# Level-0 cross attention: the place of the two-tiles-back fold in VectorE's step

## What was changed

`fold(i - 2, s)` moves behind `take_scores(i, s, 1, 1)` and `maxima(i, s, 1)` in VectorE's step. The instructions and the other engines' lists stay as they are.

```diff
                 copy_turned(i - 1, 1)
                 take_scores(i, s, 1, 0)
                 copy_turned(i - 1, 2)
-                fold(i - 2, s)
                 take_scores(i, s, 1, 1)
                 maxima(i, s, 1)
+                fold(i - 2, s)
                 copy_turned(i - 1, 3)
                 shares(i - 1, o)
```

## The computation

```python
def _L0_xattn_ref(values, key, query, mask, W_out, b_out):
    N, Lq, E = query.shape; Lk = key.shape[1]; H = 16; D = E // H
    q = query.reshape(N, Lq, H, D); k = key.reshape(N, Lk, H, D); v = values.reshape(N, Lk, H, D)
    energy = jnp.einsum('nqhd,nkhd->nhqk', q, k)
    energy = jnp.where(mask == 0, jnp.float32(-1e+20), energy)
    attn = jax.nn.softmax(energy / np.float32(np.sqrt(D)), axis=3)
    out = jnp.einsum('nhqk,nkhd->nqhd', attn, v).reshape(N, Lq, H * D)
    return out @ W_out.T + b_out
x = x + _L0_xattn_ref(ctx_1024, ctx_1024, _layernorm(x, axis=-1), mask_Bx1xSxS2_ik1, L0_xattn_W_out, L0_xattn_b_out)
...
```

## Where the time went without the edit

| what | us |
|---|---|
| median of three runs | 1805.31 (1803.33 to 1805.99) |
| profiled execution, own time | 1808.76 |
| its span in the profile | 1807.0 |
| busy in the span: TensorE, VectorE, ScalarE, GpSimd | 1412.7, 1252.3, 995.4, 614.2 |
| first to last score take of the stage (line 540) | 36.9 to 477.7 |

### Profiler output for the unedited kernel

One profiled execution on the slowest core, in us unless ns is written; L12 is line 12 of the kernel. 1 busy time (PEld: TensorE's weight loads), 2 busy tenths in 40 slices (PEclk: granted clock), 3 DMA queues, 4 the chain that ended last, 5 costly groups with the idle time before them and its releaser, 6 DMA issues. The chain is left out here.

```text
span 1807.0 us, 58040 instructions
## 1 busy us (share of the span) xinstructions
PE 1412.7 (78%) x21410; PEld 1081.6 (60%) x21410; DVE 1252.3 (69%) x3909; ACT 995.4 (55%) x2595; POOL 614.2 (34%) x622
## 2 busy tenths in 40 slices
PE   3888888888768636888648999689978963299983
PEld 2666666666556524344426996456657851289983
DVE  6798899989748795476562554646667877566654
ACT  3788888888646324566322553268546742155541
POOL 3455545554311103333115003312105620646063
PEclk8899999999869767899769999799999986599997
DMA  7223332332010320000065111246100003123232
GB/s 164 50 74 89 78 73 72 88 81 61 3 21 2 113 74 2 1 2 1 1 178 131 44 48 43 70 139 181 55 5 3 0 1 96 53 88 103 59 99 90
DMA packets 131910, 114.59 MB, mean 63 GB/s; under 512 B 18120, under 2 KB 120336, under 8 KB 131600
## 3 DMA queue, kind: packets, MB, share of 16 engines
q1 hardware_dynamic: 125584, 99.42, 20.2%
q0 software_dynamic: 6144, 12.60, 2.4%
HBM read 84.69 MB, written 27.30 MB: 62 GB/s over the span
## 5 line engine op out<-in xcount | busy, mean ns | idle before, releaser
L478 ACT ACTIVATE a_prob<-a_prob,a_bias 128x256 f32<-128x256 f32 x512 | 253.2, 499 | 14.6 <-DVE a_score_l L560 14.5
L540 DVE CUSTOM_DVE_ANT_0 a_prob<-a_pS,a_mask_f 128x256 f32<-128x256 f32 x512 | 186.2, 420 | 28.5 <-PE a_pS L671 18.4
L443 POOL TENSOR_TENSOR a_spreader<-a_share,a_qmask 128x512 f32<-128x512 f32 x64 | 65.8, 1049 | 196.7 <-DVE a_share L577 196.7
L436 POOL TENSOR_SCALAR a_mask_f<-a_mask_i 128x1028 f32<-128x1028 int32 x32 | 119.0, 3718 | 5.1 <-issue 2.5
L671 PE MATMUL a_pS<-a_ctxT,a_q_heads 32*32 32x256 f32 x4096 | 98.0, 394 | 24.9 <-DVE a_top L540 12.2
L682 PE MATMUL a_pA<-ident,a_prob 128*128 128x128 f32 x512 | 96.3, 311 | 6.6 <-ACT a_probT L487 4.1
L682 PEld LDWEIGHTS a_pA<-ident,a_prob 128*128 128x128 f32 x512 | 71.8, 208 | 47.8 <-issue 47.2
L478 ACT ACTIVATION_READ_ACCUMULATOR a_prob<-a_prob,a_bias 128x1 f32 x512 | 97.8, 191 | 0.0
L2141 POOL DMA_INDIRECT f_rows<-f_slots_out,f_slot x64 | 62.8, 981 | 91.8 <-issue 68.8
L567 DVE COPY a_probT<-a_pB 128x512 f32<-128x512 f32 x128 | 88.1, 688 | 6.3 <-PE a_pB L686 6.2
L2132 POOL DMA_INDIRECT f_slots_in<-f_rows,f_slot x64 | 65.4, 1021 | 70.0 <-issue 41.2
(11 more groups left out here) (535 smaller groups left out, 4049.8 us busy)
## 6 DMA issues: line engine op xcount, KB each, us to landing
a_mask_i<-in_mask_Bx1xSxS_ik SPq DMA_DIRECT2D x128, 128.5 KB, 4.3
a_ctx_n<-in_ctx SPq DMA_DIRECT2D x32, 512.0 KB, 4.2
c_ctx_n<-in_ctx SPq DMA_DIRECT2D x16, 512.0 KB, 3.9
xln<-in_ctx SPq DMA_DIRECT2D x16, 512.0 KB, 3.9
f_slots_in<-zero SPq DMA_DIRECT2D x22, 256.0 KB, 3.2
f_rows<-f_slots_in SPq DMA_DIRECT2D x88, 64.0 KB, 1.9
f_slots_out<-f_res SPq DMA_DIRECT2D x88, 64.0 KB, 1.6
e_slots_in<-zero SPq DMA_DIRECT2D x10, 256.0 KB, 3.1
```

What stands on the lines that cost most here:

```text
L436: nc.gpsimd.tensor_scalar(mask_f[:, s, :, :], mask_i[:, o, :, :], 0.0, MASKED, ALU.is_equal, ALU.mult).then_inc(maskf_ready, 1)
L478: last = nc.scalar.activation(prob[:, s, b, g, :], prob[:, s, b, g, :], ACT.Exp, bias=bias[:, s, m:m + 1], scale=SCALE, accum_out=total[:, ...
L540: last = nc.vector.tensor_tensor_reduce(prob[:, s, b, g, :], pS[:, g, e, :], mask_f[:, s, b, 0:KC * P], 1.0, LOWEST, ALU.add, ALU.max, top ...
```

## Timing with the edit

Slower: a run takes 2.1% more time than it did.

| | before | after |
|---|---|---|
| median (lowest to highest), us | 1805.54 (1803.33 to 1805.99), 4 runs | 1844.89 (1843.82 to 1846.07), 4 runs |
| ratio after to before | | 1.0210, 95% interval 1.0196 to 1.0224 |
| profiled execution: own time, span, us | 1808.76, 1807.0 | 1846.07, 1844.3 |
| first take of tile 2 to first take of tile 31, us | 60.60 to 466.96 | 60.91 to 506.21 |
| one step, that stretch divided by 29, us | 14.01 | 15.36 |

The kernel became slower by 39.35 us. The stretch between the two takes grew from 406.36 to 445.30 us, by 38.94 us, so the loss lies in this stage.

What follows compares the result with a forecast made beforehand. VectorE was taken to nearly bound the stage, with the fold just in time for TensorE's in-order projection. The step goes from 13.84 to 15.3 us; 1.35 us counted in 30 tiles, 40 us in all, gives 1846 us, range 1827 to 1866.

Steps and rivals of the forecast that it cites:

- The main cause: TensorE's in-order list: a later `attnT` delays the projection and the next context turn and scores behind it; 1846 us.
- That the fold was just in time: At TensorE's projection: prior work ended at 213.03, `attnT` at 213.07, projection began at 213.13 us, so no spare time.
- That VectorE nearly bounds the stage: VectorE's step: 13.84 us from first take to first take, with little idle time before a take.
- That the next scores wait for the stored context, and earlier banks buy nothing: First-half scores on TensorE: banks released about 1.9 us earlier gain nothing, since scores wait for ScalarE's later context store.
- the 3.4 that were put into the sum: Path from `attnT` to the next take: 3.21 us to the scores' end, then some 0.2 us.
- That the first part of the step stays as it was: First take to end of `attnT`: 9.93 us becomes 11.88, adding only the 1.95 us of takes and maxima.
- That the clock stays: TensorE's granted clock in this stage: the prediction's sum had no term for a change in it.
- slack: Some steps have a little spare time, so 1.35 us of loss is counted per step, 40 us in all.
- The top of the range: Slowest time forecast, 1866 us: the full 1.95 us lost in each of 30 steps.
- The other side: TensorE's wait is made up, earlier maxima remove VectorE's 0.2 us waits: 6 us, 1799 us; chance 0.06 for over 0.2% faster.

## Afterwards

### Why the prediction was right, and where some of its steps were not

**The main cause.** The loss of 39 us comes from TensorE's in-order list: the projection waits for `attnT`, the fold's last output, and everything that TensorE does for the next step stands behind it. The change made `attnT` late, and TensorE's wait at the projection grew from 1.7 to 55.4 us over the stage. This is shown by two runs. With the fold late and only the projection moved behind the next context turn and scores, the kernel took 1802.1 us instead of 1844.9. With the old order and only the 0.29 us instruction that writes `attnT` moved behind the maxima, it took 1845.1 us. The prediction named this cause, the direction, and 1846 us.

**That the fold was just in time.** The prediction read from the old trace that TensorE's previous work ended at 213.03 us, `attnT` at 213.07, and the projection began at 213.13, so that any delay of `attnT` is a delay of TensorE. That step held. The Trainium skill, in "TensorE: Matmul & The Clock Gate", section "Part 2: What happens when you issue a matmul", says that matmuls stay in program order and only weight loads are pulled ahead. The trace agrees: the context turn, which needs nothing from the fold, began at 226.70 us, right after the projection of 226.38.

**That VectorE nearly bounds the stage.** The runs leave this open. With the projection out of the way, the step fell to 13.86 us, hardly below the old 14.01, which agrees with a limit near there. But TensorE was busy for as long as VectorE in that run (from 100 to 200 us TensorE for 88.99 us and VectorE for 88.22), and VectorE still waited 18.9 us for scores, so it is not shown that VectorE sets the limit.

**That the next scores wait for the stored context, and earlier banks buy nothing. This step was wrong.** The prediction took the path from `attnT` to the end of the scores as projection, context turn, ScalarE's store, scores, 3.2 us, and some 0.2 us to the take. But the context turned in that step belongs to the next tile; the scores of this tile use one that was stored a step earlier. In the old trace the scores started 0.08 us after that store ended (214.72 and 214.80), and the profile named the store as the releaser, as the event that ended last. What the scores did wait for was the score banks: both halves of the scores, not the second alone, wait until VectorE has emptied them. The last take ended at 214.54, 0.26 us before the scores. One step earlier the profile names that take as the releaser, with the same distance (199.97 and 200.23):

```profile
199.89 0.08 DVE L540 DVE_READ_ACCUMULATOR2_ANT a_top<- 128x1 f32 x1
200.23 1.48 PE L671 MATMUL a_pS<-a_ctxT,a_q_heads 32*32 32x256 f32 x64 [0.68 <-DVE a_top L540]
...
214.46 0.08 DVE L540 DVE_READ_ACCUMULATOR2_ANT a_top<- 128x1 f32 x1
```

In the trace after, the scores start at 227.23 us, while the store only begins at 227.34. The change had emptied the banks by 224.08, ahead of the projection, so the scores followed the context turn at once. So at full clock the path from `attnT` to the take is 2.6 us, about 0.8 us shorter than the 3.4 that were put into the sum: the earlier banks, said to buy nothing, took that much off the path.

**That the first part of the step stays as it was. This term was mis-sized.** The prediction added 1.95 us of takes and maxima to the old 9.93 us and had `attnT` end 11.88 us into the step. It ended at 12.34 in the mean, 0.46 us later. That arose in the step's first half: in the mean the second half's first take came 6.65 us after the step's first take where it had been 6.16. The late context turn keeps ScalarE waiting (its store begins at 227.34 and the second copy of probabilities only at 232.71), the second context turn waits 0.72 us for that copy, and the second-half scores come behind it. With the context turn alone freed from the wait, that take came at 6.39 us and the kernel took 1821.3 us. With the scores put ahead of the projection and of the context turn, which so stayed late, it took 1842.1 us. Both ways thus matter; how the loss divides between them was not settled.

**That the clock stays. The sum had no term for it.** The granted clock was 1.00 in the stage before and 0.95, 0.95 and 0.93 in the three stretches of 100 us from 100 to 400 us after. The block of scores behind the idle wait took up to 2.38 us where 1.48 was usual; around that block, from 257 to 260 us, the granted clock was 0.50, the lower of the two levels, 1.2 GHz. So the lower clock reached the path. Five matmuls without use in that wait brought the clock back to 1.00 and 9.3 us with it (1835.6 us). The Trainium skill, in "TensorE: Matmul & The Clock Gate", section "Part 1: The HAM clock gate", says that the array's default is the throttled state and that activity releases it; the run agrees, since the same idle wait, filled, left the clock at 1.00.

**How the sum still came out.** The prediction's step was 11.88 + 3.4 = 15.3 us against one step of 13.84, cut to 1.35 us of loss for slack, an allowance that it gave no working for. Measured were 12.34 + 3.02 = 15.36 us against a mean step of 14.01, also 1.35 us. The path behind `attnT` was 0.8 us too long at full clock; the first half was 0.5 us too short, and the clock added 0.4 us to the path. The errors cancelled, so the close total is luck in those terms. The cause was not. Of the 30 steps that were counted, 29 lie between two first takes and carry 38.94 us of the 39.35; TensorE waited in 30. The top of the range does not follow from its own working either: 1.95 us in 30 steps are 58.5 us, which makes 1864 and not 1866.

**The other side.** The way to a faster kernel that was named, earlier maxima that take away VectorE's waits, for 1799 us, was closed as long as the projection stood where it was. With the projection moved, the time came near: 1802.1 us, 0.998 of the time before (0.9963 to 0.9989). But VectorE's waits did not go away: it waited 18.9 us for scores where it had been 15.0. So the named reason is not shown. With the projection moved but the fold in its old place the kernel took 1816.3 us. There the scores waited 30.1 us for the banks and the add to `x` 19.0 us for the projection; with the fold moved too they waited 1.3 and 2.5 us. That is where the move of the fold seems to gain, and no run takes the two apart.

### What to carry to other kernels

Before an instruction is moved back on one engine, look who waits for its output, and what stands behind that wait in the other engine's in-order list: 0.29 us of VectorE work, delivered 2.3 us later in the step, cost as much as the whole move. Where a consumer was just in time, move the consumer together with the producer; here the same change then goes from 2.1% slower to 0.2% faster than the kernel before. And hold a named releaser against the semaphore in the code: the store that ended 0.08 us before the scores had nothing to do with their start.

### What the runs showed of the hardware that was not expected

Idle waits of TensorE of about 1.9 us, one in each step of 15 us, were enough to bring the granted clock of this stage from 1.00 to between 0.93 and 0.95. The cost showed in the instructions right behind the wait, where it hurt: the score block of 1.48 us took 1.94 or 2.38 us in some of the steps. With most of that wait filled by five matmuls whose result nobody reads the clock stayed at 1.00, though a step still lasted 15.05 us. With the scores put ahead of the projection, where the wait at it came to 15.3 us in 24 steps, the clock was 1.00, 0.98 and 1.00 in the three stretches, though the kernel took 1842.1 us.
